# Routing tokens to expert blocks through DRAM, a layer norm per tile, and recurrent groups in stages

### What does this kernel compute?

```python
xn = _layernorm(x)
# s: gated recurrence over the tokens
i_raw, f_raw, g_raw = xn @ Wi, xn @ Wf, xn @ Wg
i_raw = causal_depthwise_conv(i_raw, conv_i)      # 4 taps
f_raw = causal_depthwise_conv(f_raw, conv_f)
f = sigmoid(f_raw)
i = silu(i_raw) * (1.0 - f)
h_t = f_t * h_(t-1) + i_t                         # scan
s = (h * rsqrt(mean(h * h) + eps) * w * silu(g_raw)) @ Wo
# g: 8 experts, the best two of each token
gates = softmax(xn @ Wg + bg)
topk_gates, topk_idx = top_k(gates, 2)            # then normalized to sum 1
expert_out = einsum('nd,edo->neo', xn, We) + be   # 1024 x 1024 per expert
g = silu(sum(expert_out[topk_idx] * topk_gates))
x = x + s * g
```

### Which lines change?

- Layer 1's tokens are sorted by expert. VectorE works out from the router's scores each token's two places in a list of 39 blocks of 128 rows, which an expert's rows fill up to a whole block. GpSimd scatters the rows of xn1 into the list in DRAM by indirect DMA. Each block is loaded with a transposing DMA and multiplied by one expert, whose weights TensorE addresses by a register that it loads from a table; the bias is one more matmul. ScalarE evacuates the products and stores them in DRAM, and indirect DMAs gather each token's two rows, which ScalarE and VectorE weigh and add. The expert blocks stand in stages 11 to 30 of the 40 of the recurrence, two to a stage.
- All expert weights lie in SBUF as BF16. GpSimd's DMAs cast them, and the weights of layer 1's projections, from F32 to BF16 in DRAM during layer 0, 44 casts; 13 DMAs in stage A write the list full ahead of time.
- The second layer norm runs per tile in stage B, and xn1 goes through DRAM; the barrier and the read-back are gone.
- The recurrent groups are in a pipeline: projections of group s + 3, taps of s + 2, activations of s + 1 and scan of s in one stage. The forget gate is a tanh of half the argument and a tensor_scalar in place of a sigmoid.
- The gated output is stored in DRAM and loaded back ahead of the output projection.

```diff
+            if 2 <= t < 15:
+                x0 = 3 * (t - 2)
+                e.dma_start(out=xs_d[128 * x0:128 * (x0 + 3), :].rearrange("(b p) d -> p b d", p=128),
+                            in_=wq_sb[:, 0:3 * D].rearrange("p (b d) -> p b d", d=D)).then_inc(sm("xs_fill"), 16)
...
+        def o_store(k):
+            if k < 0 or k % 5 == 0:
+                return
+            m, j, o = k // 5, o_count(k) - 1, GRL[k % 5][0] - WARM
+            e.wait_ge(sm("o_full"), j + 1)
+            e.dma_start(out=o_d[128 * m:128 * (m + 1), o:o + 512], in_=slg[j % 3][:]).then_inc(sm("o_st%d" % (j % 3)), 16)
+
...
+        def xs_load(b):
+            if b == 0:
+                e.wait_ge(sm("scat"), 32 * 16)
+            if b >= 3:
+                e.wait_ge(sm("e_mm"), 2 * (b - 3) + 2)
+            e.dma_start_transpose(blocks(xsT[b % 3][:, :]), blocks(xs_d[128 * b:128 * (b + 1), :])).then_inc(
+                sm("xsT_ld%d" % (b % 3)), 16)
...
+        e.wait_ge(sm("b_free"), 1)
...
+        for s in range(-3, NG):
+            o_store(s - 1)
+            nb = blocks_at(s + 1)
+            if nb:
+                xs_load(nb[0])
...
+        o_store(NG - 1)
+        e.wait_ge(sm("i_mm"), NG)
+        e.wait_ge(sm("f_mm"), NG)
...
+            e.dma_start(out=oT[:, T_MAIN * c:T_MAIN * (c + 1)], in_=o_d[128 * c:128 * (c + 1), :]).then_inc(sm("oT_ld"), 16)
...
+        def xn1_norm(t):
+            e.wait_ge(sm("ln1_b"), t + 2)
+            wt(e, "xn1_st", 16 * t)
+            e.activation(out=xb1[:], in_=s_b[t % 2][:], func=AF.Identity, bias=ln_ab[:, 2 * t + 1:2 * t + 2],
+                         scale=ln_ab[:, 2 * t:2 * t + 1]).then_inc(sm("xn1_full"), 1)
...
             e.wait_ge(sm("conv_f"), 3 * (k + 1))
-            e.activation(out=cf[k % 2][:, 0:gn], in_=cf[k % 2][:, 0:gn], func=AF.Sigmoid).then_inc(sm("f_sig"), 1)
+            e.activation(out=cf[k % 2][:, 0:gn], in_=cf[k % 2][:, 0:gn], func=AF.Tanh,
+                         scale=0.5).then_inc(sm("f_tanh"), 1)
...
+        def y_evac(b, n):
+            e.wait_ge(sm("e_mm"), 2 * b + n + 1)
+            wt(e, "ys_st%d" % n, 16 * b)
+            if b == 0:
+                e.wait_ge(sm("tab_full"), 2)
+            e.activation(out=ysh[n][:], in_=pp[6 + n][:], func=AF.Copy).then_inc(sm("ev"), 1)
+
+        def y_store(b):
+            for n in range(2):
+                e.wait_ge(sm("ev"), 2 * b + n + 1)
+                e.dma_start(out=ys_d[128 * b:128 * (b + 1), 512 * n:512 * (n + 1)], in_=ysh[n][:]).then_inc(
+                    sm("ys_st%d" % n), 16)
...
+        def ln1_stats(t):
+            e.wait_ge(sm("x1_full"), t + 1)
+            wt(e, "ln1_b", t + 1 if t > 0 else 0)
+            ln_stats(s_b[t % 2], 128, "ln1")
...
         def gate_scan(k):
             gn = GRL[k % 5][1]
             e.wait_ge(sm("i_silu"), k + 1)
-            e.wait_ge(sm("f_sig"), k + 1)
+            e.wait_ge(sm("f_tanh"), k + 1)
             e.scalar_tensor_tensor(out=ci[k % 2][:, 0:gn], in0=cf[k % 2][:, 0:gn], scalar=-1.0,
                                    in1=ci[k % 2][:, 0:gn], op0=ALU.add, op1=ALU.mult).then_inc(sm("gate"), 1)
             e.wait_ge(sm("gate"), k + 1)
+            e.tensor_scalar(out=cf[k % 2][:, 0:gn], in0=cf[k % 2][:, 0:gn], scalar1=0.5, scalar2=0.5,
+                            op0=ALU.mult, op1=ALU.add).then_inc(sm("f_half"), 1)
+            e.wait_ge(sm("f_half"), k + 1)
             if k % 5 == 0:
                 init = 0.0
...
-        def expert_add(ei, T):
-            for n in range(2):
-                u = 2 * (NTM * ei + T) + n
-                dst = acc[:, D * T + 512 * n:D * T + 512 * (n + 1)]
...
-                else:
-                    e.wait_ge(sm("acc_add"), u - 2 * NTM + 1)
-                e.scalar_tensor_tensor(out=dst, in0=pp[4 + 2 * (T % 2) + n][:],
-                                       scalar=alp_sb[:, NEXP * T + ei:NEXP * T + ei + 1], in1=dst,
-                                       op0=ALU.mult, op1=ALU.add).then_inc(sm("acc_add"), 1)
...
+        def combine(T):
+            e.wait_ge(sm("gb_ld%d" % (T % 3)), 16 * (T // 3 + 1))
+            e.wait_ge(sm("ga_sc"), T + 1)
+            e.scalar_tensor_tensor(out=mo[:, D * T:D * (T + 1)], in0=gb[T % 3][:], scalar=al2[:, T:T + 1],
+                                   in1=ga[T % 3][:], op0=ALU.mult, op1=ALU.add).then_inc(sm("mo_sum"), 1)
...
+        for s in range(-1, NG):
+            conv(s + 1, rawi, ci, conv_i_sb, "i")
+            if s >= 0:
+                gate_scan(s)
+                gated(s)
+            conv(s + 1, rawf, cf, conv_f_sb, "f")
...
+        def cast(c):
+            what, i = CASTS[c]
+            if what == "wifg":
+                src, dst = pin["Wifg"][128 * i:128 * (i + 1), :], wifg_d[128 * i:128 * (i + 1), :]
+            elif what == "we":
+                src, dst = pin["WeE"][32 * i:32 * (i + 1), :], weE_d[32 * i:32 * (i + 1), :]
+            else:
+                src, dst = pin["Wo1"][32 * i:32 * (i + 1), :], wo1_d[32 * i:32 * (i + 1), :]
+            e.dma_start(out=dst.rearrange("p (j c) -> p j c", c=D),
+                        in_=src.rearrange("p (j c) -> p j c", c=D)).then_inc(sm(what + "_c"), 16)
+
...
+            if i >= 16 and i % 2 == 0 and done < len(CASTS):
+                cast(done)
+                done += 1
         for t in range(NT - 3, NT):
...
+        e.sem_inc(sm("b_free"), 1)
+        e.wait_ge(sm("we_c"), 16 * 4 * NEXP)
+        for c in range(KC):
+            e.dma_start(out=blocks(wec[c][:, 0:6 * D], D),
+                        in_=weE_d[0:768, D * c:D * (c + 1)].rearrange("(x p) d -> p x d", p=128)).then_inc(sm("we_ld"), 16)
+        e.wait_ge(sm("xrow_ld"), 16 * KC)
+        e.wait_ge(sm("xs_fill"), 16 * 13)
+        e.wait_ge(sm("idx_full"), 2)
+        for T in range(NTM):
+            for dst in (idx1, idx2):
+                e.indirect_dma_start(out=xs_d[:, :], out_offset=bass.IndirectOffsetOnAxis(ap=dst[:, T:T + 1], axis=0),
+                                     in_=wec[T // 2][:, 6 * D + D * (T % 2):6 * D + D * (T % 2 + 1)],
+                                     in_offset=None).then_inc(sm("scat"), 16)
+        e.wait_ge(sm("tab_full"), 2)
...
+            e.indirect_dma_start(out=ga[T % 3][:], out_offset=None, in_=ys_d[:, :],
+                                 in_offset=bass.IndirectOffsetOnAxis(ap=idx1[:, T:T + 1], axis=0)).then_inc(
+                sm("ga_ld%d" % (T % 3)), 16)
+            e.indirect_dma_start(out=gb[T % 3][:], out_offset=None, in_=ys_d[:, :],
+                                 in_offset=bass.IndirectOffsetOnAxis(ap=idx2[:, T:T + 1], axis=0)).then_inc(
+                sm("gb_ld%d" % (T % 3)), 16)
...
+        def expert(b):
+            e.wait_ge(sm("xsT_ld%d" % (b % 3)), 16 * (b // 3 + 1))
+            if b == 0:
+                e.wait_ge(sm("tab_full"), 2)
+                e.wait_ge(sm("we_ld"), 16 * 2 * KC)
+                e.wait_ge(sm("be_ld"), 16)
+                e.wait_ge(sm("r_const"), 15)
...
+            oh = ohm[:, bass.ds(w, 128)]
...
+                at_n = v if n == 0 else v + 512
...
+                ins = e.matmul(pp[6 + n][:], oh, be_rep[:, 512 * n:512 * (n + 1)], start=True, stop=False)
...
+                for c in range(KC):
+                    ins = e.matmul(pp[6 + n][:], xsT[b % 3][:, 128 * c:128 * (c + 1)], wec[c][:, bass.ds(at_n, 512)],
...
+        for s in range(-3, NG):
+            l1_mm(s + 3, ((0, "i"), (1, "f")))
...
+            rms_mm(s - 1)
+            for b in blocks_at(s)[0:1]:
+                expert(b)
+            l1_mm(s + 3, ((2, "g"),))
+            for b in blocks_at(s)[1:2]:
+                expert(b)
+        rms_mm(NG - 1)
+        e.wait_ge(sm("oT_ld"), 16 * KC)
```

More of the change, by code:

```diff
@@ L152, in build_program @@
     xn1T = alloc("D", "xn1T", (128, KC * TP), BF16)
[L153 to L157, removed]
+    wim = [alloc("D", "wim%d" % i, (128, D), BF16) for i in range(4)]
+    rawi = [alloc("D", "rawi%d" % i, (128, 520)) for i in range(2)]
@@ L175, in build_program @@
[L175 to L190, removed]
+    zz = alloc("D", "zz", (128, 128 + NTM), BF16)
+    xsT = [alloc("D", "xsT%d" % i, (128, D), BF16) for i in range(3)]
+    ET = NEXP * NTM
+    umat = alloc("R", "umat", (128, 128), BF16)
+    omat = alloc("R", "omat", (128, 128), BF16)
+    msum = alloc("R", "msum", (128, ET), BF16)
@@ new lines, in build_program @@
+    zr = alloc("R", "zr", (128, NTM))
+    zex = alloc("R", "zex", (128, NTM))
+    pos = alloc("R", "pos", (128, 2 * NTM))
+    nbt = alloc("R", "nbt", (128, 4 * NEXP))
+    free_group("R")
+    ysh = [alloc("D", "ysh%d" % i, (128, 512)) for i in range(2)]
+    be_rep = alloc("D", "be_rep", (128, D), BF16)
+    ohm = alloc("D", "ohm", (128, NEXP * 128), BF16)
+    wec = [alloc("D", "wec%d" % c, (128, NEXP * D), BF16) for c in range(KC)]
+    free_group("D")
+    oT = alloc("F", "oT", (128, KC * TP), BF16)
@@ L194, in build_program @@
+    gap1 = alloc("F", "gap1", (128, 4 * D), BF16)
+    wo1_sb = alloc("F", "wo1_sb", (128, KC * D), BF16)
```

(182 more changed lines are left out.)

609 lines of the change are left out of this document (323 added, 286 removed).

### Where does the old version spend its time?

One profiled execution on the slowest core, in us unless ns is written; L12 is line 12 of the kernel. 1 busy time (PEld: TensorE's weight loads), 2 busy tenths in 40 slices (PEclk: granted clock), 3 DMA queues, 4 the chain that ended last, 5 costly groups with the idle time before them and its releaser, 6 DMA issues.

```text
span 2188.7 us, 23791 instructions; the slowest of 8 cores (2154.1 to 2188.7 us)
## 1 busy us (share of the span) xinstructions
PE 1561.3 (71%) x7203; PEld 702.6 (32%) x7203; DVE 1488.7 (68%) x1957; ACT 673.4 (31%) x1013; POOL 395.3 (18%) x225
## 2 busy tenths in 40 slices
PE   0166768743321699998989810669889899898996
PEld 0032323321110244443434300324434444444443
DVE  5899999955999688788887503536656565565643
ACT  1233333321121222222222103653343444344220
POOL 2211121111222233334343320000000000000015
PEclk9987777876655788889998755779999999999998
DMA  9566667645435134343442378012320302302218
GB/s 188 144 145 161 158 155 164 140 105 121 103 87 119 24 80 101 69 103 77 100 94 61 89 153 194 9 37 38 53 39 16 53 12 43 54 1 39 39 35 254
DMA packets 245825, 200.09 MB, mean 91 GB/s; under 512 B 214380, under 2 KB 214780, under 8 KB 244164
## 3 DMA queue, kind: packets, MB, share of 16 engines
q1 hardware_dynamic: 241828, 166.57, 31.3%
q0 software_dynamic: 3872, 32.01, 8.6%
HBM read 152.42 MB, written 26.21 MB: 82 GB/s over the span
## 4 chain that ended last, share of the span: by engine, by line
PE 49%; DVE 24%; issue 16%; DMA 6%; ACT 3%; DVEq 1%; POOL 1%; POOLq 0%; SPq 0%; ACTq 0%
PE pp L1156 20%; PE pp L1103 8%; DVE ubuf L668 6%; DVE uam L653 5%; PE pp L1050 5%; PE pp L1052 5%; PE pp L1067 4%; PE pp L981 3%; DVE uam L659 2%; DMA xn1T<-xnbf_c 2%; DVE usc L656 2%; PE pp L1186 2%; DMA ubuf<-wg_nat 1%; DVE ubuf L648 1%; DVE qss L706 1%
## 5 line engine op out<-in xcount | busy, mean ns | idle before, releaser
L1050 PE MATMUL pp<-wgT,xqT 128*128 128x512 bf16 (+1 forms) x816 | 320.5, 399 | 188.6 <-DVE ubuf L648 162.8
L1156 PE MATMUL pp<-weE,xn1T 128*128 128x512 bf16 x2048 | 448.1, 380 | 0.0
L906 POOL TENSOR_TENSOR ubig<-ubig,usc 128x1024 bf16<-128x1024 bf16 (+1 forms) x136 | 251.9, 1852 | 908.9 <-DVE ubig L671 908.9
L1052 PE MATMUL pp<-wuT,xqT 128*128 128x512 bf16 (+1 forms) x816 | 319.3, 398 | 0.0
L1156 PEld LDWEIGHTS pp<-weE,xn1T 128*128 128x128 bf16 x2048 | 200.5, 98 | 242.7 <-issue 2.2
L815 DVE SCALAR_TENSOR_TENSOR acc<-pp,alp_sb,acc 128x512 f32<-128x512 f32 x256 | 187.2, 748 | 129.5 <-PE pp L1156 127.9
L1103 PE MATMUL pp<-xn1T,wim 128*128 128x512 bf16 (+1 forms) x896 | 201.5, 387 | 98.5 <-DMA xn1T<-xnbf_c 53.6
L407 ACT ACTIVATE ubig<-ubuf 128x1024 bf16<-128x1024 f32 (+1 forms) x136 | 138.1, 1016 | 404.4 <-DVE ubuf L661 383.7
L1067 PE MATMUL pp<-wdT,hqT 128*128 128x512 bf16 x748 | 190.5, 414 | 40.9 <-DMA wdT<-ubig 34.5
L770 DVE SCALAR_TENSOR_TENSOR ci<-rawi,conv_i_sb,ci 128x512 f32<-128x512 f32 (+1 forms) x120 | 80.1, 668 | 194.4 <-ACT ci L552 194.4
L653 DVE TENSOR_REDUCE uam<-ubuf 128x64 f32<-128x1024 f32 (+1 forms) x136 | 158.6, 1166 | 49.4 <-DMA ubuf<-wg_nat 21.1
(11 more groups left out here) (166 smaller groups left out, 1647.3 us busy)
## 6 DMA issues: line engine op xcount, KB each, us to landing
xbuf<-xin SPq DMA_DIRECT2D x34, 512.0 KB, 5.1
weE<-WeE POOLq DMA_DIRECT2D x8, 2048.0 KB, 16.5
ubuf<-wg_nat SPq DMA_DIRECT2D x22, 512.0 KB, 3.6
ubuf<-wu_nat SPq DMA_DIRECT2D x22, 512.0 KB, 3.6
s_scr<-s_t SPq DMA_DIRECT2D x17, 512.0 KB, 3.1
s_b<-s_scr SPq DMA_DIRECT2D x17, 512.0 KB, 5.6
xr<-xin SPq DMA_DIRECT2D x17, 512.0 KB, 6.6
x_scr<-s_b SPq DMA_DIRECT2D x17, 512.0 KB, 2.9
```

What stands on the lines that cost most here:

```text
L906: e.tensor_tensor(out=out, in0=out, in1=each16(usc[r], nb), op=ALU.mult).then_inc(sm("u_full"), 1)
L1050: e.matmul(pp[2 * (s % 3)][:, 0:n], lhs, wgT[:, IFF * k + o:IFF * k + o + n], start=(k == 0), stop=(k == KC - 1))
L1052: ins = e.matmul(pp[2 * (s % 3) + 1][:, 0:n], lhs, wuT[:, IFF * k + o:IFF * k + o + n], start=(k == 0), stop=(k == KC - 1))
L1156: ins = e.matmul(pp[4 + 2 * (T % 2) + n][:], xn1T[:, TP * c + WARM + 128 * T:TP * c + WARM + 128 * (T + 1)], weE[ei % 2][:, D * c + 512 * ...
```

### How fast was the old version?

| | |
|---|---|
| time, median of 3 | 2166.6 us (2164.66 to 2169.42) |
| span of the profiled execution (slowest core) | 2188.7 us |
| spans of the 8 cores in it | 2154.1 to 2188.7 us |
| busy: PE / DVE / ACT / POOL | 1561.3 / 1488.7 / 673.4 / 395.3 us |
| chain that ended last: PE / DVE / issue / DMA | 49% / 24% / 16% / 6% |
| HBM read / written by a core | 152.42 / 26.21 MB |

### What was predicted before the run?

The prediction took layer 1 to be bound by TensorE, busy for 510 of 550 us, mostly with experts. From 2166.6 us it took 250 off for layer 1 and added 35 for layer 0: about 1950 us, range 1850 to 2050.

### Did it help?

Run time went down by 7.6%.

The change made the kernel faster: the ratio to the kernel before is 0.924, with a 95% interval from 0.9208 to 0.9272, and the median is 2003.1 us, 163.5 less than 2166.6. These are lines of the page of the kernel after, of its slowest core.

The account below looks back on a forecast made before the run.

Parts of the forecast that it names:

- The main cause: Layer 1's experts: 39 blocks of 18 matmuls, 702 in place of 2048, so TensorE loses about 294 us.
- The price of 13 us for a stage with two blocks: Layer 1's expert stages: two blocks cost TensorE 36 + 22 matmuls, 13 us; the 20 stages take 260 us.
- The forecast for all of layer 1: From 1245 us on, layer 1 takes 695 us against 944, 250 us less.
- the boundary: The slow boundary, 100 us with 34.52 us of matmuls, shrinks to about 30.
- 14 stages of 9: Part of layer 1's 23 other stages, which go at VectorE's pace: about 9 us a stage, 205 us.
- 35 of waits for the gathers: Layer 1, stages 34 to 39: 35 us of waits for the gathers are added.
- 125 for the reload of the gated output: End of layer 1: reload of the gated output, projection and last store take 125 us, where 99 stood.
- what layer 0 pays: Layer 0: stage A and the FFN together lose 35 us.
- 25 us for stage A: Layer 0's stage A: casts and fills slow it by some 25 us, with DMA share 0.67 and VectorE at 92%.
- 10 us for the statistics of the second norm in the FFN: Layer 0's FFN: the statistics of the second norm cost it 10 us.
- That ScalarE keeps up without the table loads of the sigmoid: Layer 1's recurrence: ScalarE loses the sigmoid's table loads, 51.3 us, and keeps up.
- The strongest way to the other side: Saturated DMA queues delay stage A and expert weights 150 us, scatters and gathers expose 150: 2215 us; chance of slower 0.07.

### Why was the prediction right, and where it missed?

The forecast was 1950 us, in a range from 1850 to 2050. With the change the kernel takes 0.924 of its time (0.9208 to 0.9272), about 2003 us: faster as forecast and in the range, 163.5 us of gain where 217 were forecast.

The main cause is the one that the forecast named. The tokens sorted by expert need 39 blocks of 18 matmuls, 702 in place of 2048, and TensorE had been busy for 536 of the 576 us between the first expert stage and the end of the projections. From the first expert matmul to the last the kernel took 650 us before and takes 269 now. Running each block's matmuls three times, 1950 in all, with every other part of the change in place (one run), stretched that to 541 us and the span from 2006.8 to 2271.6 us, above the kernel before. The price of 13 us for a stage with two blocks, 260 for the 20, was right within 4%.

The forecast for all of layer 1 was 250 us less. From the last matmul of layer 0's FFN to the end it took 915 us and takes 661, 254 less. That this agrees so closely is partly luck. The forecast was 695 us in place of 944. Both are some 30 us above what was measured, in part because its count starts at 1245 us of core 2, 23 us ahead of that core's last FFN matmul. And the terms missed both ways:

- Ahead of the first expert block the forecast had 196 us (30 for the boundary, 14 stages of 9, 40 in which the first block waits for the scatters and the last expert weights). The two slowest cores took 196, the six others 176 to 181. On the slowest core the first block waited only 0.6 us; on the six others it stood 13 to 22 us for the last expert weights. Most of the waiting lies earlier. On the slowest core ScalarE stood 29.6 us for a store of the gated output, and TensorE 28.0 for projection weights; later ScalarE stood another 18 us, for what the trace doesn't show. The store and the weights are issued by SyncE, which was held for 28.9 us by eight loads of 512 KB that come first in its order, while GpSimd's loads of the expert weights kept the DMA engines full (a share of 1.00 from 1372 to 1402 us). This reading is from the trace alone.
- Behind the experts the forecast had 241 us: nine stages of 9, 35 of waits for the gathers, and 125 for the reload of the gated output, the projection and the last store. It took 196: 93 to the end of the last stage, where 116 were forecast, and 102 in place of the 125. VectorE stood 34.5 us ahead of its combines, as if to the forecast, but that they agree is luck: 21.3 of these fall after the last stage, while the output weights were still being loaded, and lie off the chain that ended last.

The step that missed is what layer 0 pays: 35 us were forecast and 104 measured. The forecast had 25 us for stage A and 10 us for the statistics of the second norm in the FFN; measured were 20 (14 by the median of the cores) and 84. The first was right in kind and near in size: with 9 of the 44 casts the first matmul of the FFN came 13 us earlier by the median of the cores, which is where it had been before the change. The second was a sum without a wait: it left out where in VectorE's order the statistics stand. They stand right behind the rounding of a unit (a tile's activations in the FFN are quantized in three units of up to 1024 columns) whose scaling on GpSimd must be over before GpSimd can make the x1 that the statistics read. So VectorE stood 7.1 us per tile, 92.5 us in 13 waits. TensorE, which from the first down matmul to the last gate matmul had been busy for 440 of 488 us, ran dry behind it: its wait for what VectorE rounds grew from 47.7 to 107.8 us. With the same instructions one unit later that wait is 46.6 us, the FFN takes 766 us in place of 826, and the kernel is 57 us faster still (0.8975 of the kernel before, 0.8956 to 0.8994).

That ScalarE keeps up without the table loads of the sigmoid was right for the stages with experts, where it was busy for 121 of 269 us. It lost more loads than the 51.3 us that were named, as those of the silu went too: 102.7 us in three groups before, 2.6 after. With the sigmoid put back, and the tensor_scalar that the tanh needs taken out, the kernel lost 39 us, of which the expert stages show 20, though ScalarE's busy time in them was only 171 of 289 us. A likely reading is that table loads that stand in the chain of a stage cost time without ScalarE being full: VectorE's wait for the gate's activation in these stages grew from 20.0 to 66.2 us. The Trainium skill says the same of their size, in "ScalarE activation tables: per-element evaluation and per-set limits", section "What a function is on this engine": functions of different sets lie one load of 1283 ns apart, and functions of one set need none. The trace agrees, 1283 ns a load; in the recurrence with the tanh only 2 loads stand ahead of the silu and none ahead of the tanh.

The strongest way to the other side was DMA queues so full that stage A and the expert weights come 150 us late, and scatters and gathers that expose another 150. It didn't come: the DMA share of stage A did rise to 1.03, but that cost 14 to 20 us, and the waits for the expert weights and the gathers are those told above. What the pipeline in stages is worth by itself was not measured.

### What carries over to other kernels?

Work that is moved out of a barrier into a busy stage is priced by its place in each engine's order, not by its duration: look up which instruction of another engine it reads from, and what that engine must finish first. Where the answer is "the unit that I have just handed over", put one more unit in between; here that was worth 57 us with no instruction changed. A sort that saves two thirds of the matmuls was worth its DMA traffic here, where TensorE had filled nine tenths of the stretch, but price the loads at both of its ends, where nothing is left to hide them. And compare the same stretch on several cores: 20 us of one stretch belonged to two of the eight.

### What did the runs show of the hardware?

- Some of VectorE's operations stretch while GpSimd works. In the kernel with the statistics moved, where VectorE no longer waits, these rows of the timeline stand near each other:

```profile
999.51 1.22 DVE L840 SCALAR_TENSOR_TENSOR ubuf<-ubig,ubuf 128x1024 f32<-128x1024 bf16 x1
...
1004.37 2.35 POOL L1117 TENSOR_TENSOR s_b<-s_b,g_t 128x1024 f32<-128x1024 f32 x1
...
1005.22 2.58 DVE L833 TENSOR_TENSOR ubuf<-ubuf,uam 128x1024 f32<-128x1024 f32 x1
1006.92 3.09 POOL L1120 TENSOR_TENSOR s_b<-s_b,xr 128x1024 f32<-128x1024 f32 x1 [0.20 <-POOL s_b L1117]
1007.72 3.37 DVE L840 SCALAR_TENSOR_TENSOR ubuf<-ubig,ubuf 128x1024 f32<-128x1024 bf16 x1
```

The operation of line 840 takes 3.37 us beside GpSimd's, and 1.22 alone; it ends 1.1 us after GpSimd's does. That of line 833 takes 2.58 us, against 1.23 alone (at 998.36 us), and also ends 1.1 us after the operation of GpSimd that it met. The mean of line 840 at 128 x 1024 was 1792 ns in the FFN, against 1218 in the kernel as changed and 1818 in the kernel before. So part of the wait that was removed came back as longer operations, which the kernel before had too. The Trainium skill, "SBUF — State Buffer", section "Who interferes with whom", has a VectorE instruction with two SBUF inputs contend with a GpSimd instruction that reads SBUF, over ports that are an exclusive lock; the trace agrees.

- On cores 0 and 1 ScalarE's queue went slowly ahead of the first expert block, in one stretch of the kernel after. On core 1 it spent about 0.87 us on each instruction, from 1458 us on, and then stood 18 us with no releaser that the trace knows; core 0 has such a stall of 19.2 us. Rows of the chain of waits of core 1 (start, duration, what):

```profile
1479.69 0.87 ACTq L103
1480.62 0.20 ACT rawi L648
...
1481.41 0.86 ACTq L103
...
1483.14 0.88 ACTq L647
1484.02 18.11 another core or an unknown queue
```

GpSimd issued the 32 scatters in that time (1447 to 1488 us, 1.06 us each), but they can't be the cause alone: cores 2 and 4 issue the same scatters, and ScalarE runs there at its usual pace and without the stall. No run here tells why. These two cores are the ones that took 196 us ahead of the first expert block where the others took 176 to 181.

- Loading a register and addressing the moving matrix by it cost TensorE nothing that shows: the 624 expert matmuls have a median of 379 ns and no idle time before them, as the 2048 of before.
